# Layer-norm statistics of two token tiles in one instruction over interleaved elements

## The edit

One statistics instruction now reads both token tiles of a layer norm, 512 elements to a partition, with the elements of the two tiles in turn: element 0 of tile 0, element 0 of tile 1, element 1 of tile 0, and so on. Two neighbours in this order are 1,024 bytes apart in memory. What the instruction keeps of its even elements is then tile 0, and of its odd elements tile 1. The joining instructions are gone; ScalarE divides the sum of squared deviations by 256 in its logarithm. Some of VectorE's instructions stand in another order, and the wait for x1 is one wait for both tiles.

```diff
@@ -216,8 +216,7 @@
         x1 = sb("x1", [P, 2, NT, D])
         rows = sb("rows", [P, 4, NT, ROW])
         h2_t = sb("h2_t", [P, KC, NT, P])
-        st = sb("st", [P, 3, NT, 6])
-        mv = sb("mv", [P, 3, 2, NT, 2])
+        st = sb("st", [P, 3, 2, NT, 3])
         lnv = sb("lnv", [P, 3, NT])
         rstd = sb("rstd", [P, 3, 2, NT])
         sigma = sb("sigma", [P, NT])
@@ -304,7 +303,6 @@
         s_chead = sem("context_head_ready")
         s_crest = sem("context_rest_ready")
         s_row = [sem(f"rows_scattered{n}") for n in range(4)]
-        s_st = [sem(f"stats{n}_ready") for n in range(3)]
         s_mv = [sem(f"moments{n}_ready") for n in range(3)]
         s_ln = [sem(f"log_var{n}_ready") for n in range(3)]
         s_rstd = [sem(f"rstd{n}_ready") for n in range(3)]
@@ -873,7 +871,8 @@
             def inverse_root(n, b):
 
                 act.wait_ge(s_mv[n], b.times(1, 1))
-                act.activation(lnv[:, n, :], mv[:, n, b.buf(2), :, 1], ACT.Ln, bias=eps[:, 0:1]).then_inc(s_ln[n], 1)
+                act.activation(lnv[:, n, :], st[:, n, b.buf(2), :, 2], ACT.Ln, bias=eps[:, 0:1],
+                               scale=1.0 / D).then_inc(s_ln[n], 1)
                 act.wait_ge(s_ln[n], b.times(1, 1))
                 if n == 2:
                     act.activation(sigma[:], lnv[:, n, :], ACT.Exp, scale=0.5)
@@ -900,7 +899,7 @@
                 if b.i is not None or b.c >= 4:
                     act.wait_ge(s_row[b.buf(4)], (b - 4).uses(4, 32))
                 for t in range(NT):
-                    a = act.activation(rows[:, b.buf(4), t, S_COL:S_COL + 1], mv[:, 2, b.buf(2), t, 0:1], ACT.Identity,
+                    a = act.activation(rows[:, b.buf(4), t, S_COL:S_COL + 1], st[:, 2, b.buf(2), t, 1:2], ACT.Identity,
                                        bias=sigma[:, t:t + 1], scale=-1.0)
                 a.then_inc(s_nmr[2], 1)
 
@@ -1028,20 +1027,15 @@
                 dve.wait_ge(s_split, n + 4)
                 dve.tensor_copy(part[:, 2, :], rest[:, 1, :]).then_inc(s_split, 1)
 
-            def stats(n, b, src):
-                for t in range(NT):
-                    i = dve.bn_stats(st[:, n, t, :], src[:, t, :])
-                i.then_inc(s_st[n], 1)
-
-            def moments(n, b):
-                for t in range(NT):
-                    i = dve.bn_aggr(mv[:, n, b.buf(2), t, :], st[:, n, t, :])
-                i.then_inc(s_mv[n], 1)
+            def moments(n, b, src):
+
+                dve.bn_stats(st[:, n, b.buf(2)].rearrange("p t m -> p (t m)"),
+                             src.rearrange("p t d -> p d t")).then_inc(s_mv[n], 1)
 
             def mean_shift(n, b):
 
                 dve.wait_ge(s_rstd[n], b.times(1, 1))
-                dve.scalar_tensor_tensor(out=nmr[:], in0=mv[:, n, b.buf(2), :, 0], scalar=-1.0,
+                dve.scalar_tensor_tensor(out=nmr[:], in0=st[:, n, b.buf(2), :, 1], scalar=-1.0,
                                          in1=rstd[:, n, b.buf(2), :], op0=ALU.mult, op1=ALU.mult).then_inc(s_nmr[n], 1)
 
             def copy_scores(b):
@@ -1128,7 +1122,7 @@
                 dve.wait_ge(s_mv[1], b.times(1, 1))
                 for t in range(NT):
                     i = dve.scalar_tensor_tensor(out=scaled[:, t, :], in0=att[:, t, :],
-                                                 scalar=mv[:, 1, b.buf(2), t, 0:1], in1=gamma_sb[:],
+                                                 scalar=st[:, 1, b.buf(2), t, 1:2], in1=gamma_sb[:],
                                                  op0=ALU.subtract, op1=ALU.mult)
                 i.then_inc(s_scaled, 1)
 
@@ -1170,36 +1164,22 @@
                     for n in pieces(s.c - 3, 1):
                         fold_bias(n)
                 if b.exists():
-                    for t in range(NT):
-                        dve.wait_ge(s_x1, b.times(NT, t + 1))
-                        i = dve.bn_stats(st[:, 2, t, :], x1[:, b.buf(2), t, :])
-                    i.then_inc(s_st[2], 1)
+                    dve.wait_ge(s_x1, b.times(NT, NT))
+                    moments(2, b, x1[:, b.buf(2)])
                 if f.exists():
                     copy_scores(f)
-                if b.exists():
-                    dve.wait_ge(s_st[2], b.times(1, 1))
-                    settle(dve, s_passed[0])
-                    moments(2, b)
+                if nxt.exists():
+                    dve.wait_ge(s_x[nxt.buf(4)], nxt.uses(4, 16))
+                    moments(0, nxt, x_sb[:, nxt.buf(4)])
                 if f.exists():
                     dve.wait_ge(s_sc, f.times(1, 1))
                     settle(dve, s_passed[0])
                     top_values(f)
-                if nxt.exists():
-                    dve.wait_ge(s_x[nxt.buf(4)], nxt.uses(4, 16))
-                    if nxt.i is not None or nxt.c >= 1:
-                        dve.wait_ge(s_mv[0], (nxt - 1).times(1, 1))
-                    stats(0, nxt, x_sb[:, nxt.buf(4)])
                 if f.exists():
                     dve.wait_ge(s_top, f.times(1, 1))
                     settle(dve, s_passed[0])
                     top_indices(f)
-                if f.exists():
                     score_gaps(f)
-                if nxt.exists():
-                    dve.wait_ge(s_st[0], nxt.times(1, 1))
-                    settle(dve, s_passed[0])
-                    moments(0, nxt)
-                if f.exists():
                     indices_as_floats(f)
                 if p.exists():
                     add_attention(p)
@@ -1207,13 +1187,9 @@
                     mark_experts(f)
                 if p.exists():
                     dve.wait_ge(s_att, p.times(1, 1))
-                    stats(1, p, att)
+                    moments(1, p, att)
                 if nxt.exists():
                     mean_shift(0, nxt)
-                if p.exists():
-                    dve.wait_ge(s_st[1], p.times(1, 1))
-                    settle(dve, s_passed[0])
-                    moments(1, p)
                 if f.exists():
                     pick_ranks(f)
                 if p.exists():
```

## The program it belongs to

```python
def _layernorm(x, axis=-1, eps=1e-05):
    m = jnp.mean(x, axis=axis, keepdims=True)
    v = jnp.var(x, axis=axis, keepdims=True)
    return (x - m) / jnp.sqrt(v + eps)

# cross-attention, on h = _layernorm(x)
kv  = jnp.einsum('bthd,bthe->bhde', k, v)
att = jnp.einsum('bqhd,bhde->bqhe', q, kv) * scale
x   = x + layer_norm(att.reshape(B, T_dec, D_MODEL) + h, ln_gamma, ln_beta)

# experts, on tokens = _layernorm(x)
logits = jnp.einsum('bsh,eh->bse', tokens, gate_w)
top2_w, top2_idx = jax.lax.top_k(jax.nn.softmax(logits, axis=-1), 2)
y   = jax.nn.relu(jnp.einsum('nh,edh->ned', flat, expert_w) + expert_b[None, :, :])
sel = jnp.take_along_axis(y, flat_idx[:, :, None], axis=1)
x   = x + jnp.sum(sel * flat_w[:, :, None], axis=1)
```

## Where the time went without the edit

| quantity | value |
|---|---|
| median of 3 runs | 935.9 us (931.19 to 935.95) |
| the profiled execution, its own time | 936.44 us |
| its span | 934.7 us |
| TensorE matmul busy over the span | 790.9 us (85%) |
| VectorE busy over the span | 695.6 us (74%) |
| ScalarE busy over the span | 614.0 us (66%) |
| GpSimd busy over the span | 590.3 us (63%) |

### One profiled run, no edit

One profiled execution on the slowest core, in us unless ns is written; L12 is line 12 of the kernel. 1 busy time (PEld: TensorE's weight loads), 2 busy tenths in 40 slices (PEclk: granted clock), 3 DMA queues, 4 the chain that ended last, 5 costly groups with the idle time before them and its releaser, 6 DMA issues.

```text
span 934.7 us, 23261 instructions
## 1 busy us (share of the span) xinstructions
PE 790.9 (85%) x5549; PEld 682.2 (73%) x5550; DVE 695.6 (74%) x2867; ACT 614.0 (66%) x1722; POOL 590.3 (63%) x704
## 2 busy tenths in 40 slices
PE   4999999899898999989996687778788799877760
PEld 3777678788787887878884587777676699766650
DVE  4888999899998998989997376677765467444540
ACT  3787889799897997979994255455553466544540
POOL 3267666566565565656665176777777477777775
PEclk9999999999999999999996799999999899999995
DMA  6425455566555665655631688999987999999952
GB/s 204 154 73 152 153 173 193 189 212 224 186 190 187 200 231 170 211 188 192 225 106 53 210 283 286 297 306 311 318 296 259 273 383 374 296 294 286 296 171 77
DMA packets 138513, 207.50 MB, mean 222 GB/s; under 512 B 39718, under 2 KB 75049, under 8 KB 138185
## 3 DMA queue, kind: packets, MB, share of 16 engines
q1 hardware_dynamic: 113740, 131.56, 45.2%
q0 software_dynamic: 24448, 74.14, 21.4%
q10 hardware_dynamic: 256, 1.08, 0.3%
HBM read 89.91 MB, written 118.97 MB: 223 GB/s over the span
## 4 chain that ended last, share of the span: by engine, by line
DVE 24%; issue 23%; PE 23%; POOL 11%; DMA 9%; ACT 5%; SPq 3%; DVEq 0%; POOLq 0%; ACTq 0%
POOL out_rows L638 7%; PE ps_q L709 4%; POOL bins L638 4%; DMA row_in<-bins 4%; DVE st L1033 4%; DMA bins<-row_in,put_at 3%; DVE mv L1038 3%; DVE st L1175 3%; DVE scaled L1130 3%; DVE att L1117 2%; PE ps_mg L697 2%; SPq L497 2%; PE ps_ht L769 1%; DVE x L1143 1%; DVE kvm L1123 1%
## 5 line engine op out<-in xcount | busy, mean ns | idle before, releaser
L638 POOL DMA_INDIRECT bins<-row_in,put_at x143 | 141.4, 989 | 67.5 <-issue 37.4
L638 POOL DMA_INDIRECT out_rows<-xh,put_at x143 | 148.0, 1035 | 56.0 <-issue 40.5
L623 POOL DMA_INDIRECT bins<-rows x128 | 131.7, 1029 | 75.9 <-POOL rows L616 50.3
L709 PE MATMUL ps_q<-h_t,wq 128*128 128x256 f32 x512 | 135.1, 387 | 12.2 <-ACT h_t L935 12.1
L581 POOL TENSOR_TENSOR c_rest<-c_sb,c_head 128x240 fp32r<-128x240 f32 x64 | 44.3, 692 | 132.0 <-DVE x L1143 128.8
L709 PEld LDWEIGHTS ps_q<-h_t,wq 128*128 128x128 f32 x512 | 93.1, 193 | 30.2 <-issue 14.7
L830 PE MATMUL ps_q<-we_head,row_head 128*128 x288 | 89.4, 310 | 8.5 <-DVE row_rest L1301 8.3
L1328 DVE SCALAR_TENSOR_TENSOR row_in<-row_in 128x256 f32<-128x256 f32 x144 | 63.5, 483 | 32.6 <-ACT row_in L995 31.2
L876 ACT ACTIVATE lnv<-mv,eps 128x2 f32<-128x2 f32 x192 | 55.3, 288 | 45.5 <-DVE mv L1038 41.6
L831 PE MATMUL ps_q<-we_head,row_rest 128*128 x288 | 82.8, 288 | 0.0
L596 POOL TENSOR_TENSOR x_beta<-xh,beta_sb 128x512 f32<-128x512 f32 x64 | 82.0, 1281 | 1.2 <-DVE x L1143 1.2
(11 more groups left out here) (180 smaller groups left out, 2504.5 us busy)
## 6 DMA issues: line engine op xcount, KB each, us to landing
bins<-zeros SPq DMA_DIRECT2D x48, 768.0 KB, 4.5
row_in<-bins SPq DMA_DIRECT2D x128, 260.0 KB
row_in<-bins SPq DMA_DIRECT2D x160, 132.0 KB
xh<-in_x SPq DMA_DIRECT2D x64, 256.0 KB
c_sb<-in_ctx_t SPq DMA_DIRECT2D x64, 120.0 KB, 2.5
we<-in_we_t SPq DMA_DIRECT2D x8, 512.0 KB, 6.5
bins<-row_in,put_at POOLq DMA_INDIRECT x143, 3.8
out_rows<-xh,put_at POOLq DMA_INDIRECT x143, 4.1
```

Of the source, the lines that this page charges most:

```text
L623: pool.indirect_dma_start(out=bins[0], in_=r[:, t, :], out_offset=bass.IndirectOffsetOnAxis(ap=r[:, t, POS_COL:POS_COL + 1].bitcast(I32), ...
L638: pool.indirect_dma_start(out=bins[1] if k == 0 else out, in_=row_in[:, t, :] if k == 0 else y[:, t, :], out_offset=bass.IndirectOffsetOnA ...
L709: mm = pe.matmul(ps_q[dc][:, 0:S], wq[:, c, dc * P:(dc + 1) * P], h_t[:, c, :, :], start=(c == 0), stop=(c == KC - 1))
```

## Forecast, written ahead of the run

VectorE and TensorE were both taken as near their limit in the dense stage; about 15 us from shorter steps plus a few from idle time made about 18 us less, 918 us, range 898 to 970, the expert stage unchanged.

## Measured

New time over old: 0.9652, so faster.

| | before | after |
|---|---|---|
| median | 934.29 us (929.9 to 936.56, 10 runs) | 902.06 us (898.1 to 905.33, 9 runs) |
| profiled execution: its time, its span | 936.44 us, 934.7 us | 899.04 us, 897.3 us |
| VectorE busy, instructions | 695.6 us, 2,867 | 663.5 us, 2,291 |

The ratio of the times is 0.9652, with a 95% interval from 0.9629 to 0.9675: 32 us less.

The account below looks back on a forecast made before the run.

Parts of the forecast that it names:

- 0.68 us for one statistics instruction over 512 elements: Dense stage, VectorE: the interleaved read keeps the rate of about 1.05 ns an element and 145 ns besides; three take 2.04 us.
- The fear that elements 1,024 bytes apart would cost twice as much: Dense stage: one statistics instruction takes about 1.22 us, VectorE alone limits the step, kernel about 972 us; three chances in ten.
- the 15.3 us of idle time ahead of the loop's first statistics: VectorE's loop trips: this idle time shrinks a little, giving a few us beyond the shorter steps.
- The average step of 7.3 us: Dense stage: one step taken as 380/52 = 7.3 us on average.
- 0.95 us a step: Dense stage, VectorE: 3.0 us of statistics and joins removed, 2.04 us added, about 0.95 us a step back.
- 0.25 to 0.35 us: Dense stage: the saving a step that reaches the end before TensorE takes over as the limit.
- the gap of 0.17 us: TensorE, dense stage: its weight loads already follow each other with gaps of about 0.17 us, so it limits next.
- about 15 us from shorter steps: Dense stage: 0.25 to 0.35 us a step over 52 loop and late steps, about 15 us.
- 3 us from the pauses: VectorE's loop trips: a few us from the 15.3 us of idle time before the first statistics, which shrinks a little.
- The term that was waved through: The pauses: 15.3 us of idle time before the loop trips' first statistics shrinks a little, forecast as 3 us.
- the term that was argued with care: Shorter dense steps: 0.25 to 0.35 us each over 52 steps until TensorE limits, about 15 us.

## Afterwards

### Why the change won 32 us where 18 were forecast

**The main cause.** The changed kernel is faster (902.1 us against 934.3) because VectorE, which set the pace of the dense stage, no longer stands still at the jumps of its loop and has less to do in each step. The pauses are the larger part. Before, each of the five jumps back to the head of VectorE's loop left it without instructions for about 3 us, 15.3 us in all. With the jump announced ahead and every statistics and joining instruction left in place, the loop's 48 steps fell from 348.6 to 330.7 us, by 17.9 us. The change brought them to 322.1 us, another 8.6 us, which is 0.18 us a step: the rest of the gain in the loop. The runs don't separate the saved work in it from the changed order of VectorE's instructions. The written-out steps ahead of the loop gave 3.9 us more in the traces; what limits those wasn't tried.

**What the pause was.** It was the loading of VectorE's own code. The queue that carries code moved 51 packets before and 23 after, the missing ones five in each trip of VectorE's loop, and 26 with the jump announced. The loop had 408 instructions and now has 297. Lengthening the changed loop to 425 with unused signals brought loads and pauses back at two positions in memory (50 packets and five pauses of 3.7 to 3.9 us at one of them), and moving the longer loop of the kernel before did not take its pauses away. So without an announced jump the length of the loop decided, and not the positions tried; how long it may be, between 297 and 408 instructions, the runs don't say, and the loop of 297 was not moved. Length is not all: with the jump announced a loop of 409 instructions ran from 175 to 457 us without a packet of code, over four of its five jumps back, and why is open; the trace shows no load ahead of those jumps. Without an announced jump one wait was 2.94 us, and the first packet of code came 1.6 us behind that jump. What the expectations call a fetch block shows in the traces only as the size of the packets: about 8 KB each (0.42 MB in 51 before, 0.23 MB in the 28 that are gone). Where in a block the loop begins is what the edits set; no trace shows it.

**The interleaved read costs next to nothing.** The prediction took 0.68 us for one statistics instruction over 512 elements, and this step was right: 693 to 706 ns were measured. The fear that elements 1,024 bytes apart would cost twice as much, an estimate of the author's that put the kernel at 972 us, did not come true; against 680 ns for an addition over 512 contiguous elements the difference is at most 26 ns. No contiguous statistics instruction of that length was run.

**The step that failed: the pauses.** The prediction counted the 15.3 us of idle time ahead of the loop's first statistics, and said without a reason that it "shrinks a little". It went altogether: with the jump announced the steps with a pause gave 15.6 us. The steps right behind three of the pauses gave another 2.3 us; there TensorE, idle during the pause, had been granted half its clock (0.50) for 3.4 us each time. Together this is the 17.9 us, where about 3 were forecast. The row said "issue", a wait for no other engine, five times in six trips. That was the sign to ask what five jumps share, and what fewer instructions do to it. The average step of 7.3 us hid it: most steps took 6.9 us, and five took about 10.

**The limit within a step: right in kind, wrong in size and in its owner.** The prediction took 0.95 us a step off VectorE, the difference of the durations of the old and the new instructions. VectorE's busy time fell by half of that: from 695.6 to 663.5 us, 0.50 us for each of the 64 batches. Durations overlap those of the neighbours: VectorE's groups from 100 to 480 us of the kernel before add up to 442.5 us, while the engine was busy for 357.4. How much of the shortfall this makes up the runs don't say. Of the 0.95 us the prediction let 0.25 to 0.35 us reach the end, with TensorE as the next limit; this bound does not follow from the gap of 0.17 us that it named, and the row with that gap shows a wait of TensorE for ScalarE's copy. The steps shortened by 0.18 us. And TensorE wasn't the next limit alone: without 0.46 us of its matmuls a step the changed kernel took 901.4 us, without about 0.2 us of ScalarE's work a step 902.2 us, without both 885.1 us. TensorE's own stream of work and the chain through ScalarE (its copies, the product of keys and values, the second projection of q, its normalisation) are equally long, 6.7 us a step. Busy shares hid the second: ScalarE shows 94% where TensorE shows 100%. In the kernel before with the jump announced, VectorE was the limit by itself: the same two matmuls less left it at 921.2 us against 921.7, although TensorE's modelled busy time showed 100% there too.

**The sum.** Forecast were about 15 us from shorter steps and 3 us from the pauses. The loop gave 8.6 and 17.9 us. The term that was waved through was six times its forecast size, the term that was argued with care little more than half of its own, and the 3.9 us ahead of the loop were not forecast at all. That 902.1 us still lies between the 898 and 970 us that were stated is in part luck: the two terms missed in opposite directions, and nothing in the prediction said how the lower end could be reached.

### What to carry to other kernels

Idle time put down to "issue" that came once in each trip of VectorE's loop was here a cost of the jump. Where such a row stands, count the engine's instructions in the trip and look at the code queue: here a shorter loop, and by itself an announced jump, took all of it. The announced jump had a price behind the loop's end, 3.5 us. When one engine's work is cut in a pipeline of near-equal engines, look early for the next limit, among chains across engines as well as among busy shares; here it stopped the gain after 0.18 of 6.9 us.

### What the runs showed of the hardware that was not expected

- VectorE read 512 interleaved elements, neighbours 1,024 bytes apart, in 693 to 706 ns on average, within 4% of an addition over 512 contiguous elements (680 ns).
- Sixteen semaphore signals that nobody waits for, at the end of each of VectorE's steps, came about 0.1 us apart, made the steps away from the jumps 0.3 to 1.0 us longer (7.0 to 7.7 us instead of 6.6 to 6.8 us) and brought 27.9 us of waits between the end of x1 and its statistics.
- Behind three of the five pauses of VectorE, and nowhere else in the loop, TensorE was granted half its clock (0.50) for 3.4 us, and the steps there took 7.3 to 7.5 us instead of 6.9.
- With the jump announced, the queue of code was silent from 175 to 457 us of a loop of 409 instructions (26 packets in the whole execution); without, it carried five packets in each trip of a loop of 408.
